# Queries and keys written feature-major by the projection and spread by DMA, in place of packed transposes, in an attention kernel on one core

### Which function is being tuned?

```python
ada = jax.nn.silu(c) @ W_ada + b_ada
shift_msa, scale_msa, gate_msa, shift_mlp, scale_mlp, gate_mlp = jnp.split(ada, 6, axis=-1)
h = _modulate(_layernorm(x), shift_msa, scale_msa)
# _attention, H = 16, D = 9
qkv = h @ W_qkv + b_qkv
qkv = qkv.reshape(b, l, 3, H, D)
q, k, v = (qkv[:, :, 0], qkv[:, :, 1], qkv[:, :, 2])
scores = jnp.einsum('blhd,bmhd->bhlm', q * scale, k)
attn = jax.nn.softmax(scores, axis=-1)
o = jnp.einsum('bhlm,bmhd->blhd', attn, v).reshape(b, l, c)
x = x + gate_msa * (o @ W_proj + b_proj)
h = _modulate(_layernorm(x), shift_mlp, scale_mlp)
mlp = jax.nn.gelu(h @ W_fc1 + b_fc1, approximate=True) @ W_fc2 + b_fc2
x = x + gate_mlp * mlp
# then
U, _ = jnp.linalg.qr(P)                 # P is 144 x 64
R = expm(A)                             # A skew, 64 x 64, one per batch, from silu(cond) @ W.T + b
z = jnp.einsum('btn,nd->btd', x, U)
z_rot = jnp.einsum('btd,bde->bte', z, R)
x_rot = x + jnp.einsum('btd,nd->btn', z_rot - z, U)
```

### What does the change do?

The projection writes queries and keys with features in rows: weights regrouped by head group make three of four groups in one matmul pair each for queries and for keys, and a third pair makes the fourth group of both, in blocks of ten rows per head (nine features and one row that is zero for queries and one for keys). ScalarE copies the results to two flat tiles, and four DMAs, three from the sync queue and one from ScalarE's, spread them to the tile from which the scores are made. The maxima go through one transpose, one copy and one DMA into the tenth rows of the queries. The whole projection stands ahead of the first half of the scores' second order, the values go to bank 5. The packed transposes and their copies are gone, the scale moves into the exponential, the loading of the gates and every fourth row transfer of the skew matrix move to ScalarE's queue, and the other row transfers stand between those of queries, keys and maxima.

```diff
-        qstk = [sb(f"qstk{p}", [128, H, SL]) for p in range(2)]
-        kstk = sb("kstk", [128, H, SL])
-        QT, QM = sb("QT", [128, 4, 128]), sb("QM", [128, 4, 128])
-        KT = [sb(f"KT{p}", [128, 4, 128]) for p in range(3)]
+        QK = [sb(f"QK{p}", [128, 4, 2, 128]) for p in range(3)]
+        mx = [sb(f"mx{p}", [128, 4, 4]) for p in range(2)]
+        maxT = [sb(f"maxT{p}", [H, 128]) for p in range(2)]
+        flatQK, flatR = sb("flatQK", [P3, 2, 128]), sb("flatR", [P1, 128])
...
+            def queries_and_keys(b):
+
+                sp.wait_ge(s_flat, 2 * b + 1)
+                wait(sp, s_ST, 2 * b - 4)
+                for r in range(3):
+                    sp.dma_start(QK[b % 3][32 * r:32 * r + DX, :, :, :],
+                                 flatQK[4 * DX * r:4 * DX * r + 4 * DX, :, :]).then_inc(s_keys[b % 3], 16)
+
+            def maxima(b):
+
+                sp.wait_ge(s_maxT, b + 1)
+                sp.dma_start(QK[b % 3][D:128:32, :, 0, :], maxT[b % 2][:, :]).then_inc(s_tops[b % 2], 16)
+
+            def entries(first, last):
+
+                for i in [i for i in range(RD - 1) if i % 4 < 3][first:last]:
+                    entry_row(sp, i)
+
+            queries_and_keys(0)
+            for b in range(B):
+                if b + 1 < B:
+                    queries_and_keys(b + 1)
+                if 1 <= b < 4:
+                    entries(13 * b - 3, 13 * b - 1)
+                maxima(b)
+                if b < 4:
+                    entries(13 * b - 1 if b else 0, 13 * b + 10)
...
-            def keys_copied(b):
-                act.wait_ge(s_kT, b + 1)
+            def flattened(b):
+
+                act.wait_ge(s_qkv, b + 1)
+                wait(act, s_keys[(b - 1) % 3], keys_in(b - 1) if b else 0)
+                nc.scalar.activation(flatQK[:, :, :], banks[0:P3, 4:6, 0:128], ACT.Copy).then_inc(s_flat, 1)
+                nc.scalar.activation(flatR[:, :], bank[4][0:P1, 128:256], ACT.Copy).then_inc(s_flat, 1)
+
+            def fourth_heads(b):
+
+                act.wait_ge(s_flat, 2 * b + 2)
                 wait(act, s_ST, 2 * b - 4)
-                nc.scalar.activation(KT[b % 3][:, :, :].rearrange("p j t -> p (j t)"), bank[5], ACT.Copy).then_inc(s_KT, 1)
-
-            def queries_copied(b):
-                act.wait_ge(s_qT, b + 1)
-                wait(act, s_S, 2 * b)
-                nc.scalar.activation(QT[:, :, :].rearrange("p j t -> p (j t)"), bank[4], ACT.Copy).then_inc(s_QT, 1)
-
-            def queries_again(b):
-
-                act.wait_ge(s_qmT, b + 1)
-                wait(act, s_ST, 2 * b)
-                nc.scalar.activation(QM[:, :, :].rearrange("p j t -> p (j t)"), bank[5], ACT.Copy).then_inc(s_QM, 1)
-
-            def stacked(b):
-                act.wait_ge(s_qkv, b + 1)
-                wait(act, s_qmT, b - 1)
-                wait(act, s_kT, b)
-
-                def per_head(which):
-                    return bank[4][:, C * which:C * which + C].rearrange("p (h d) -> p h d", h=H)
-
-                nc.scalar.activation(qstk[b % 2][:, :, 0:D], per_head(0), ACT.Copy, scale=SCALE).then_inc(s_stk, 1)
-                nc.scalar.activation(kstk[:, :, 0:D], per_head(1), ACT.Copy).then_inc(s_stk, 1)
+                act.dma_start(QK[b % 3][96:96 + DX, :, :, :], flatR[:, :]).then_inc(s_keys[b % 3], 16)
+
+            def values_copied(b):
+
                 wait(act, s_pv, 2 * b - 4)
-                nc.scalar.activation(V[b % 3][:, :, VO:VO + D], per_head(2), ACT.Copy).then_inc(s_V, 1)
+                nc.scalar.activation(V[b % 3][:, :, VO:VO + D], bank[5][:, 128:128 + C].rearrange("p (h d) -> p h d", h=H),
+                                     ACT.Copy).then_inc(s_V, 1)
+
+            def maxima_copied(b):
+
+                act.wait_ge(s_maxTp, b + 1)
+                wait(act, s_tops[b % 2], tops_in(b - 2) if b > 1 else 0)
+                nc.scalar.activation(maxT[b % 2][:, :], bank[4][0:H, 0:128], ACT.Copy).then_inc(s_maxT, 1)
...
             def attention(b):
-                if weighing(b):
-                    queries_again(b - 1)
+                if only(b, 0):
+                    act.wait_ge(s_gst, 16)
+                    gd = gates_dram.rearrange("(a b) n -> a (b n)", a=1)
+                    act.dma_start(gates[:, :, :].rearrange("p b n -> p (b n)"),
+                                  gd.to_broadcast([128, B * 2 * C])).then_inc(s_gld, 16)
                 if prepares(b):
                     modulated(b + 1)
                 if closing(b):
...
                     wait(act, s_Ot, b - 2)
                     nc.scalar.activation(Osb[:, :], bank[6][:, 0:256], ACT.Copy).then_inc(s_O, 1)
                 if prepares(b):
-                    stacked(b + 1)
+                    flattened(b + 1)
+                    values_copied(b + 1)
                 if weighing(b):
                     exponentials(b - 1, 0)
+                if prepares(b):
+                    fourth_heads(b + 1)
                 if only(b, B + 1):
                     modulated_main(0)
                     modulated_main(1)
-                if prepares(b):
-                    keys_copied(b + 1)
-                    queries_copied(b + 1)
                 if 0 <= b < ENTRIES:
...
             def maximum(b, g):
                 dve.wait_ge(s_S, 2 * b + g + 1)
-                wait(dve, s_qmT, b - 1)
-                nc.vector.tensor_reduce(qstk[b % 2][:, 8 * g:8 * g + 8, D:D + 1].rearrange("p (j r) a -> p r (j a)", r=4),
-                                        scored(g).rearrange("p r (j m) -> p r j m", j=2),
+                wait(dve, s_maxTp, b - 1)
+                nc.vector.tensor_reduce(mx[b % 2][:, :, 2 * g:2 * g + 2], scored.rearrange("p r (j m) -> p r j m", j=2),
                                         AX.X, ALU.max, negate=True).then_inc(s_max, 1)
...
+            def weights_by_group():
+
+                dve.wait_ge(s_ldq, 48)
+                dve.wait_ge(s_clear, 2)
+                for to, t in ((wp1, wqkv1), (wp2, wqkv2)):
+                    for which in range(2):
+                        heads = t[:, C * which:C * which + C].rearrange("p (j r d) -> p r d j", j=4, r=4)
+                        three = to[:, P3 * which:P3 * which + P3].rearrange("p (r d j) -> p r d j", r=3, d=DX)
+                        fourth = to[:, 2 * P3:PW].rearrange("p (d j w) -> p d j w", d=DX, j=4)[:, :, :, which]
+                        nc.vector.tensor_copy(three[:, :, 0:D, :], heads[:, 0:3, :, :]).then_inc(s_wp, 1)
+                        nc.vector.tensor_copy(fourth[:, 0:D, :], heads[:, 3, :, :]).then_inc(s_wp, 1)
+                own = ident[:, C2:K2]
+                nc.vector.tensor_copy(three[:, :, D, :], own.rearrange("p (r j) -> p r j", r=1).to_broadcast([128, 3, 4])).then_inc(s_wp, 1)
+                nc.vector.tensor_copy(fourth[:, D, :], own.to_broadcast([128, 4])).then_inc(s_wp, 1)
...
+            def flat_parts(b):
+
+                return [bank[4 + p][0:P3, 0:128] for p in range(2)] + [bank[4][0:P1, 128:256], bank[5][:, 128:128 + C]]
+
             def qkv(b):
+
                 pe.wait_ge(s_hT, 2 * b + 2)
-                mm(bank[4][:, 0:3 * C], hT1[:, :], wqkv1[:, :], start=True, stop=False)
-                mm(bank[4][:, 0:3 * C], hT2[:, :], wqkv2[:, :], start=False, stop=True).then_inc(s_qkv, 1)
-
-            def stack_T(dst, stack, done):
-                for j in range(4):
-                    ins = pe.transpose(dst[:, 128 * j:128 * j + 128], stack[:, 4 * j:4 * j + 4, :].rearrange("p h s -> p (h s)"),
-                                       ident[:, :])
-                ins.then_inc(done, 1)
-
-            def keys_T(b):
-                pe.wait_ge(s_stk, 2 * b + 2)
-                wait(pe, s_QM, b - 1)
-                stack_T(bank[5], kstk, s_kT)
-
-            def queries_T(b):
-                pe.wait_ge(s_stk, 2 * b + 2)
-                pe.wait_ge(s_V, b + 1)
-                wait(pe, s_qz, b - 1)
-                stack_T(bank[4], qstk[b % 2], s_qT)
-
-            def queries_again_T(b):
+                wait(pe, s_flat, 2 * b)
+                wait(pe, s_V, b)
+                wait(pe, s_oT, 2 * b - 6)
+                wait(pe, s_maxT, b - 1)
+                queries, keys, _, _ = flat_parts(b)
+                mm(queries, wp1[:, 0:P3], hT1[:, :], start=True, stop=False)
+                mm(keys, wp1[:, P3:2 * P3], hT1[:, :], start=True, stop=False)
+                mm(queries, wp2[:, 0:P3], hT2[:, :], start=False, stop=True)
+                mm(keys, wp2[:, P3:2 * P3], hT2[:, :], start=False, stop=True)
+
+            def qkv_rest(b):
+
+                _, _, rest, own = flat_parts(b)
+                mm(rest, wp1[:, 2 * P3:PW], hT1[:, :], start=True, stop=False)
+                mm(own, hT1[:, :], wqkv1[:, 2 * C:3 * C], start=True, stop=False)
+                mm(rest, wp2[:, 2 * P3:PW], hT2[:, :], start=False, stop=True)
+                mm(own, hT2[:, :], wqkv2[:, 2 * C:3 * C], start=False, stop=True).then_inc(s_qkv, 1)
+
+            def maxima_T(b):
```

(89 more changed lines are left out.)

55 lines of the change are left out of this document (26 added, 29 removed).

### What did one profiled run look like?

The page is one execution under the profiler, slowest core; times in us unless marked ns, Lnnn a source line. Parts: engine busy times, 40 slices in busy tenths (PEclk is TensorE's granted clock), DMA queues, the critical chain, the costliest instruction groups (busy, mean ns, idle before and its releaser), DMA issues.

```text
span 296.1 us, 8973 instructions
## 1 busy us (share of the span) xinstructions
PE 262.7 (89%) x3219; PEld 180.7 (61%) x3219; DVE 195.8 (66%) x772; ACT 130.4 (44%) x274; POOL 109.3 (37%) x300
## 2 busy tenths in 40 slices
PE   1799799998998998999969889898869799999994
PEld 1647445666666567666657567766645435675983
DVE  7325966997768877899766856676754475741642
ACT  2104345656564545655635456554434056242121
POOL 7511352554344343565432344341340686200000
PEclk9999999999999979999999999999985599999999
DMA  7936200000000000000000000000000000000014
GB/s 190 270 83 204 120 5 10 11 11 9 3 3 2 2 3 0 3 3 3 2 2 2 3 2 0 4 6 0 4 0 2 1 2 0 2 0 0 3 40 122
DMA packets 9604, 8.41 MB, mean 28 GB/s; under 512 B 1888, under 2 KB 9158, under 8 KB 9432
## 3 DMA queue, kind: packets, MB, share of 16 engines
q1 hardware_dynamic: 9204, 7.07, 8.6%
q10 hardware_dynamic: 356, 0.75, 1.0%
HBM read 6.37 MB, written 1.20 MB: 26 GB/s over the span
## 4 chain that ended last, share of the span: by engine, by line
PE 79%; DVE 9%; issue 6%; ACT 3%; ACTq 1%; POOL 1%; DVEq 0%; POOLq 0%
PE banks L1337 7%; PE banks L1368 6%; PE banks L1380 6%; PE banks L1598 5%; PE banks L1332 5%; PE banks L1200 5%; PE banks L1396 5%; PE banks L1441 5%; PE banks L1582 4%; PE banks L1333 4%; PE banks L1417 3%; PE banks L1406 2%; PE banks L1418 1%; PE banks L1588 1%; PE banks L1600 1%
## 5 line engine op out<-in xcount | busy, mean ns | idle before, releaser
L419 POOL TENSOR_TENSOR shift<-rec,mhalf 64x1 f32<-64x1 f32 x63 | 34.5, 547 | 109.7 <-DVE rec L911 108.8
L971 DVE TENSOR_REDUCE qstk<-banks 128x8 f32<-128x1024 f32 x32 | 39.1, 1222 | 6.6 <-PE banks L1368 6.5
L561 ACT ACTIVATE E<-banks 128x1024 f32<-128x1024 f32 x32 | 32.8, 1025 | 7.1 <-PE banks L1380 6.7
L904 DVE TENSOR_SCALAR turned<-banks 128x1 f32<-128x1 f32 x64 | 9.8, 153 | 28.6 <-PE banks L1441 28.6
L1380 PEld LDWEIGHTS banks<-QM,KT 32*128 32x128 f32 x512 | 17.7, 189 | 15.1 <-issue 15.1
L1380 PE MATMUL banks<-QM,KT 32*128 32x128 f32 x512 | 23.8, 300 | 1.5 <-issue 1.5
L1368 PE MATMUL banks<-KT,QT 32*128 32x128 f32 x512 | 23.5, 298 | 1.3 <-DVE wskT L730 0.9
L1441 PE MATMUL banks<-Z,pick 64*64 64x65 f32 x256 | 21.1, 241 | 2.9 <-DVE Z L916 2.5
L1368 PEld LDWEIGHTS banks<-KT,QT 32*128 32x128 f32 x512 | 17.5, 187 | 7.7 <-issue 7.7
L1396 PE MATMUL banks<-E,V 128*32 128x128 f32 x512 | 21.1, 283 | 1.2 <-ACT E L561 0.6
L1441 PEld LDWEIGHTS banks<-Z,pick 64*64 64x64 f32 x256 | 12.9, 133 | 13.5 <-issue 8.3
(11 more groups left out here) (250 smaller groups left out, 562.3 us busy)
## 6 DMA issues: line engine op xcount, KB each, us to landing
gates<-gates_dram SPq DMA_DIRECT2D x1, 2304.0 KB, 10.0
x_all<-in_x_dram SPq DMA_DIRECT2D x4, 288.0 KB, 7.2
out_dram<-x_all SPq DMA_DIRECT2D x8, 144.0 KB, 2.0
wskew<-in_L_cond_W_dram SPq DMA_DIRECT2D x4, 283.5 KB
A<-v SPq DMA_DIRECT2D x63, 4.0 KB
wada<-in_L_cond_W_ada_dram ACTq DMA_DIRECT2D x1, 432.0 KB
wfc1a<-in_L_cond_W_fc_dram SPq DMA_DIRECT2D x1, 288.0 KB
wfc2a<-in_L_cond_W_fc_dram SPq DMA_DIRECT2D x1, 288.0 KB
```

What stands on the lines that cost most here:

```text
L419: nc.gpsimd.tensor_tensor(shift[upper64, :], rec[lower, :], mhalf[lower, 0:1], ALU.pow).then_inc(s_root, 1)
L561: nc.scalar.activation(E[:, g, :, :, :].rearrange("p r j t -> p r (j t)"), scored(g), ACT.Exp).then_inc(s_E, 1)
L971: nc.vector.tensor_reduce(qstk[b % 2][:, 8 * g:8 * g + 8, D:D + 1].rearrange("p (j r) a -> p r (j a)", r=4), scored(g).rearrange("p r (j m ...
```

### What were the times without the change?

| what | value |
| --- | --- |
| median of three runs | 296.61 us (295.73 to 297.85) |
| profiled execution: its own time | 297.87 us |
| profiled execution: span | 296.1 us |
| TensorE matmul busy | 262.7 us (89%) |
| TensorE weight load busy | 180.7 us (61%) |
| VectorE busy | 195.8 us (66%) |
| ScalarE busy | 130.4 us (44%) |
| GpSimd busy | 109.3 us (37%) |
| TensorE in the chain that ended last | 79% of the span |
| VectorE in that chain | 9% |

### Faster or slower?

Slower: a run takes 6.0% more time than it did.

The changed kernel takes 313.19 us (312.39 to 314.35), the kernel before 296.51 us in the same comparison: 1.0605 times as long, 95% interval 1.0549 to 1.0662. It is 16.7 us slower, where 279 us had been forecast.

The account below looks back on a forecast made before the run. TensorE was taken to set the pace in the batch loop until another engine is full, a batch stopping at about 9.8 us. Sum: 296.6 - 19 + 2 = about 279 us, between 270 and 289 us.

Parts of the forecast that it names:

- 19 us of gain: Batch loop: a batch stops at about 9.8 us in place of 11.0, so 1.2 x 16 = 19 us is gained.
- that the row transfers moved to ScalarE cost nothing: Batch loop: no time was put down for ScalarE issuing them; ScalarE was only said to lose 0.60 us copies and gain smaller ones.
- when the transfers of queries, keys and maxima land: Batch loop: queries and keys have some 7 us, maxima some 3 us; both should fit. Maxima 2 us late would give about 303 us.
- the size of the projection: Each batch on TensorE: eight new matmuls and one transpose take 9 x 0.14 = 1.3 us, against 3.12 us removed.
- the relief: TensorE in the batch loop: relieved of about 1.8 us a batch, 29 us in all, not all of it coming through.
- The 2 us for regrouping the weights ahead of the loop: Ahead of the first projection: regrouping the weights costs perhaps 2 us, once.
- that a round would gain 1.2 us: Batch loop: a batch of 11.0 us stops at about 9.8 us, with VectorE busy 9.8 and 8.3 us of each 11.0.
- the four banks, handed round between TensorE, VectorE and ScalarE: Batch loop: score banks pass through scores, maximum, scores again, exponential; the maximum takes 1.22 us and starts late, limiting the gain.

### Why was the prediction wrong?

Forecast were 279 us, 270 to 289; measured were 313.2 us against 296.5 before the change. Two things are to be explained: 19 us of gain that did not come, and 16.7 us of loss. The gain did not come because the new matmuls take 0.25 us each, where 0.14 was reckoned, and the removed transposes had stood in the shadow of an exponential; about half of the loss comes from the place at which ScalarE issues row transfers. A round is one turn of the batch loop, here from VectorE's first maximum of one batch to that of the next.

**Main cause of the loss.** The change put 15 of 63 row transfers of the skew matrix on ScalarE's queue, five in a row between an exponential and the modulation of the next inputs. Issuing took 3.4 us in each of three rounds, in 2.5 us of which ScalarE computed nothing; the modulation and the projection behind it came late, and TensorE, left idle, fell to half clock. Those three rounds take 40.0 us in place of 30.5, 9.5 of the 14.1 us by which the loop is longer. With the same transfers still on ScalarE but issued where it is idle, the three rounds took 32.8 us and the kernel 305.3 us: 7.2 us of the loop, and about half of the loss, belong to the place of the issues. With the transfers moved to ScalarE in the kernel before, and nothing else changed, that kernel took 301.5 us in place of 296.1. Of the 7.2 to 7.4 us by which the three rounds are shorter without these issues there, 2.8 us are TensorE's waits, and the rest fits a stretch of 10.2 us at half clock, which stood in these rounds with the issues there and in neither of the two executions without them.

**Step that failed: that the row transfers moved to ScalarE cost nothing.** The forecast asked when the transfers of queries, keys and maxima land, and there it was right: in the changed kernel nothing on TensorE waits for one inside the loop, and right ahead of it one weight load waits 1.1 us. It did not ask what issuing costs the engine that issues. The diff showed the loop of `entry_row` on ScalarE in front of the modulation, but before the change the timeline had no transfer on that queue inside the loop, and the forecast passed it over. The Trainium skill, "DMA: Bandwidth & Descriptors", under "Issuing engines are not separate DMA queues", says that starting DMAs on several engines "will only save the time on the sequencer it takes to initiate the DMA, which is usually small relative to the DMA itself". Here it was 0.68 us for a 4 KB row, where an 18 KB store landed 1.4 us after its issue, and it stood on an engine with work waiting behind it.

**Step that failed: the size of the projection.** Eight matmuls and one transpose were put at 9 x 0.14 = 1.3 us, from a transpose that takes 0.11 us. The matmuls took 2.0 us, each of them two pieces of 0.11 to 0.12 us in the trace where a transpose is one. The old projection and transposes took 3.12 us, so the relief is 3.12 - 2.0 - 0.1 = 1.0 us a round and not 1.8. The 2 us for regrouping the weights ahead of the loop did not show: the first maximum begins at 31.0 us in both kernels.

**Step that failed: that a round would gain 1.2 us.** The forecast took one round of 11.0 us for all and let it fall to 9.8; rounds before took 9.7 to 14.1 us. In the last three rounds compared, which have no stretch at half clock in either kernel, a round takes 12.27 us in place of 12.36. The removed transposes had filled the time of the exponential. TensorE now waits 10.7 us in all for exponentials to free the four banks of the scores, ahead of the scores' first order, where it did not wait before. With half of the projection moved behind the first half of the scores' second order, into that gap, the same rounds took 11.75 us, the wait fell to 1.8 us and the kernel took 304.1 us. This repair alone shortened the loop by 11.4 us, where moving the issues brought 6.9 us, part of both through the clock; even so a round gains only 0.6 us against the kernel before. That the four banks, handed round between TensorE, VectorE and ScalarE, would limit the gain was said; that the gain would be nearly nothing was not seen.

**Term that was missing: the clock.** The loop spends some 24 us at the lower level in place of 3.4, and two pairs of identical rounds with and without such a stretch put a us at half clock at 0.45 us. That gives an estimate of some 20 x 0.45 = 9 us of the 14.1. About half of it, the 10.2 us in the rounds with the issues, goes with them; the other 10.2 us stand in the rounds where the halves of the matrix exponential's series are joined, and no variant shows why they were so long. The 3.4 us in round 2 stayed with the transfers gone; the kernel before had 3.4 us too, in another round. The Trainium skill, "TensorE: Matmul & The Clock Gate", under "What's actually happening", says that the gate follows how busy the engine has recently been; the trace agrees in that TensorE was busy 5.41 of 8 and 3.84 of 6 us ahead of the two long stretches. Idle time ahead does not settle their length here: the second was 10.2 us long in the changed kernel, behind a wait of 1.57 us, and 3.4 us in the two variants with the row transfers left out or issued elsewhere, behind the same wait of 1.56 us.

**What was not the cause.** Around the second long stretch, in the round where the halves of the series are joined, the scores wait 1.6 us for a transpose put ahead of them. With the old order back the transpose still waited 1.7 us, behind those scores, and that pair of rounds took 28.0 us; it took 27.2 us in the two variants that kept the changed order and left out or moved the row transfers, at the same length of half clock. The changed kernel's 30.3 us there are 3 us more, for 6.8 us more at half clock.

**What stays open.** With the transfers issued where ScalarE is idle, the projection in two places and the old order in the round of the halves, all together, the kernel took 303.4 us, still above the kernel before. Rounds 0 and 1 are 3.0 us longer there, with 3.4 us at half clock in them, and 2.4 us longer in the changed kernel, without any. The timeline after shows TensorE waiting 0.87 and 0.97 us in them for copies of the skew entries, ahead of the scores' second order, which the old order did first; this was not tried alone. Of the five variants of the changed kernel, four were profiled in an execution in which TensorE's instructions became fast some 7 us later in the preparation, and their loops began about 4 us later. What decides this was not found. The granted clock reads 1.00 there in both (22 to 30 us); that it was the clock is read from the durations of transposes, which take 0.42 us at a granted clock of 0.5 (at 166.4 us of the changed kernel) and 0.27 us at 1.00. In the kernel with the old order in the round of the halves they took 0.42 us until past 31 us (timeline):

```profile
25.80 0.42 PE L1217 MATMUL banks<-ident,wskew 126*128 126x126 f32 x1
...
31.24 0.42 PE L1218 MATMUL banks<-ident,wskew 126*16 126x126 f32 x1
```

and in the changed kernel 0.27 us already before 25 us:

```profile
24.79 0.27 PE L1215 MATMUL banks<-ident,wskew 126*128 126x126 f32 x1
```

### What carries over to other kernels?

A DMA has two prices: its landing, and the time of the engine that issues it, 0.6 to 0.9 us here. Ask of each issue in a compute engine's stream which instruction stands behind it and who waits for that one; issued in an idle gap the same transfers cost nothing that showed (the three rounds took 32.8 us with them and 32.6 us without). Before counting work that is taken off the busiest engine as gain, look at what that work was hiding: when it goes, the wait behind it appears, here the exponential of 1.02 us. And size a new instruction by one of its own kind, since a transpose of 128 columns took 0.11 us and a matmul 0.22 us.

### What did the runs show of the hardware?

Five row transfers of 4 KB kept ScalarE's queue for 3.39 us, and three transfers of 40 KB kept the sync engine for 2.44 us, 0.81 us each, so ten times the bytes took a fifth longer. Small stalls cost more than their length where the clock falls: in the kernel after, three waits of 7.4 us together on ScalarE reached TensorE's matmuls as 2.8 us of idle time, and without them the three rounds were 7.2 us shorter. Rounds with the same instructions and no stretch at half clock repeat closely: rounds 5, 8, 9, 12, 13 and 14 differ by at most 0.02 us between the changed kernel and its variants with the row transfers left out or issued elsewhere. The stretches at half clock were 3.4, 6.9 or 10.2 us long, at varying places. How much of the scatter between 298.3 and 304.0 us that one kernel showed comes from them is not shown, as one execution of each kernel was profiled.
